# Band and content products in three strips of 32 tokens, opening loads on two queues, an alternated first iteration and four banks in the last

## The chip, the core and the metric

The kernel runs on one core of a Trainium2 chip. TensorE multiplies, VectorE (DVE), ScalarE (ACT) and GpSimd (POOL) do the elementwise work, SyncE (SP) issues most transfers. The metric is the time of one execution on the device in microseconds. Before the change it is 417.55 us, the median of three runs (417.31 to 419.71).

## The reference

A small vision tower. 32 images of 64x64x3 are cut into patches of 8, 16 and 32 pixels, each size is projected to 192 columns, and a class token is put ahead: 85 tokens an image. Then comes attention with 8 heads and relative positions, and a feed-forward block with gelu:

```python
content = jnp.einsum('bhtk,bhsk->bhts', q + r_w_bias[None, :, None, :], k)
r_k = (pos_emb @ Wrk).reshape(2 * t - 1, H, K)
rel = jnp.einsum('bhtk,rhk->bhtr', q + r_r_bias[None, :, None, :], r_k)
rel = relative_shift(rel)
attn = jax.nn.softmax(content + rel, axis=-1)
out = jnp.einsum('bhts,bhsv->bhtv', attn, v)
...
h = h + attn_out
h = h + ffn(_layernorm(h))      # 192 -> 768, gelu, 768 -> 192
```

Queries and keys have 64 columns a head, values 96. The relative product has 2 x 85 - 1 = 169 columns a token, of which token t uses the 85 that begin at 84 - t.

## The kernel before

Four images make a quad of 340 tokens; eight quads run through eight iterations. An iteration has eight slots, two for each image (an even and an odd half of the heads). In an even slot TensorE makes, for one image, the weighted sum of an earlier one (`weighted_values`, L856, 24 pieces of 32 columns), the band of a later one (`rel`, `bands`, L782 and L784), then the content scores (`content`, L826). Between them the tables `PLAN`, `PLAN_FIRST` and `PLAN_LAST` put the dense products: query and key of the next quad (`qk`, L758), values (`v`, L772), output projection of the quad before (`wo`, L870), x2 transposes (L881), `up` (L896) and `down` (L909). Transposes of the probabilities (L838) follow two slots behind their scores.

The **band** is the part of the relative product that a token needs. Rows 0 to 42 of an image are multiplied with one window of 127 columns of `p_sb`, rows 43 to 84 with another, 43 columns further left; the first with 64 columns of weights in rows 0 to 63 of the bank, the second with 42 in rows 64 to 105. VectorE adds the bias part (L1163, 106 x 508) into one of two buffers, SP writes it to DRAM (`store_band`, L524 and L526, 4 transfers an image), and reads it back with a pitch one shorter, which does the shift (`load_band`, L536). VectorE then adds it to the scores (L1176), takes the maximum (L1184), subtracts it (L1186); ScalarE takes the exponential (L991), VectorE the sum and reciprocal (L1195, L1197), POOL normalizes (L647), TensorE transposes (L838), ScalarE copies (L1000).

All of an fp32 product is two records of TensorE, a weight load and a pass each. The dense products of `qk`, `v` and `up` are five passes of rounded fp32 with high and low parts.

**Queues.** Every engine works its program in the order written. SP's order is that of `move_values` (L514, values into attention layout, 12 transfers a quad), `store_band`, `load_band`, `load_quad` and `store_quad`. **Banks.** Dense products and bands share four PSUM banks, dealt by `bank_table`: in the first iteration all four in turn, later two for `xt`, `qk`, `v` and `rel` and two for `wo`, `x2t`, `up` and `down`, in the tail all four.

**Opening.** SP issues all loads. TensorE projects 19 tiles of tokens (L715): two fine, four mid, one large, twelve fine. A few idle products (L686) are put between them. ScalarE issues the writes of the first seven and reads them back as `h_in`.

## Time and profile before

| | us |
|---|---|
| median of three runs | 417.55 |
| profiled execution | 417.65 |
| its span in the profile | 415.9 |
| TensorE busy | 396.3 (95%) |
| VectorE busy | 263.0 (63%) |
| ScalarE busy | 176.4 (42%) |
| POOL busy | 91.9 (22%) |
| transfers, mean rate | 107 GB/s |

The span is what the profile shows, from the first to the last instruction; the execution's own time is 1.75 us longer. Busy times of matmuls overlap their neighbours' ends, so a TensorE that is shown busy all the time can still have short gaps. PEclk is the share of the full 2.4 GHz that was granted.

### The profile page before, as it was taken

To read this page: it belongs to the slowest core of one execution; us is meant where nothing else is said; L and a number is where in the kernel's file an instruction comes from. 1 tells how busy PE (TensorE), PEld (TensorE's weight loads), DVE (VectorE), ACT (ScalarE), POOL (GpSimd) and SP (SyncE) were. 2 spreads that over 40 slices of the span, in tenths; PEclk is the share of its full clock that TensorE was granted. 3 is DMA by queue.
4 is the path that set the end of the run, shared out by engine and by line. 5 is a ranking of instruction groups with operands and counts; after the bars stand their busy time and mean duration, and the time that the engine had idled before them with its cause. 6 is when DMAs were issued, how large, how long until landed. Compare 5 with 4: busy or idle time off the path is not lost.

```text
span 415.9 us, 12394 instructions
## 1 busy us (share of the span) xinstructions
PE 396.3 (95%) x5014; PEld 362.8 (87%) x5014; DVE 263.0 (63%) x678; ACT 176.4 (42%) x356; POOL 91.9 (22%) x124
## 2 busy tenths in 40 slices
PE   7999998869999999999999999999999999969896
PEld 4998997759999999999999999999999998869786
DVE  0126578875749675786759674967497757863521
ACT  0111455523482347334653366234823474236431
POOL 3041542410223122311212031202231222221200
PEclk9999999998999999999999999999999999989999
DMA  7986765552534244422344144405342344410000
GB/s 243 410 210 190 257 145 126 139 128 52 125 94 105 57 106 100 110 67 59 99 116 105 31 122 104 103 24 132 93 100 57 82 97 103 92 33 9 10 18 25
DMA packets 43976, 44.48 MB, mean 107 GB/s; under 512 B 27040, under 2 KB 35760, under 8 KB 43920
## 3 DMA queue, kind: packets, MB, share of 16 engines
q1 hardware_dynamic: 42432, 42.72, 39.1%
q10 hardware_dynamic: 1456, 0.95, 0.8%
q8 instruction: 40, 0.66, 0.6%
q14 instruction: 16, 0.13, 0.1%
q0 software_dynamic: 32, 0.02, 0.1%
HBM read 20.11 MB, written 15.23 MB: 85 GB/s over the span
## 4 chain that ended last, share of the span: by engine, by line
PE 75%; DVE 8%; DMA 6%; SPq 5%; issue 3%; ACT 2%; POOLq 0%; POOL 0%; DVEq 0%; ACTq 0%
PE work_ps L758 11%; PE work_ps L909 11%; PE work_ps L896 9%; PE work_ps L870 9%; PE work_ps L772 9%; PE ot_ps L856 6%; PE s_ps L826 4%; PE pt_ps L838 4%; DMA hid<-in_pix_fine 4%; PE work_ps L784 3%; PE work_ps L782 2%; SPq L514 2%; PE work_ps L715 2%; DMA r_scratch<-arena_r 2%; DVE shifted L1186 1%
## 5 line engine op out<-in xcount | busy, mean ns | idle before, releaser
L647 POOL TENSOR_TENSOR arena_p<-arena_p,precip 85x340 f32<-85x340 f32 x64 | 48.1, 752 | 222.6 <-DVE precip L1197 222.6
L1195 DVE TENSOR_REDUCE psums<-arena_p 85x4 f32<-85x340 f32 x64 | 31.4, 491 | 43.9 <-ACT arena_p L991 43.7
L991 ACT ACTIVATE arena_p<-shifted 85x340 f32<-85x340 f32 x64 | 30.5, 486 | 66.6 <-DVE shifted L1186 66.5
L909 PE MATMUL work_ps<-w_out,hid 128*114 128x192 f32 (+1 forms) x288 | 53.0, 336 | 3.3 <-DVE x_lo L1222 2.6
L1163 DVE TENSOR_TENSOR arena_r<-work_ps,rel_bias 106x508 f32<-106x508 f32 x64 | 40.7, 678 | 19.6 <-PE work_ps L784 17.7
L870 PE MATMUL work_ps<-w_o,arena_o 128*114 128x192 f32 (+1 forms) x288 | 51.2, 327 | 1.3 <-ACT arena_o L1009 1.3
L909 PEld LDWEIGHTS work_ps<-w_out,hid 128*114 128x114 f32 (+1 forms) x288 | 47.1, 182 | 4.7 <-DVE x_lo L1222 2.9
L870 PEld LDWEIGHTS work_ps<-w_o,arena_o 128*114 128x114 f32 (+1 forms) x288 | 46.0, 178 | 1.7 <-issue 1.6
L1000 ACT COPY arena_p<-pt_ps 85x340 f32<-85x340 f32 x64 | 27.9, 437 | 44.6 <-PE pt_ps L838 44.0
L1186 DVE TENSOR_TENSOR shifted<-st_sb,smax 85x340 f32<-85x340 f32 x64 | 36.1, 564 | 2.2
L856 PE MATMUL ot_ps<-arena_p,arena_v 85*32 85x85 f32 x1536 | 35.1, 238 | 1.6 <-ACT arena_p L1000 1.6
L782 PE MATMUL work_ps<-p_sb,q_sb 64*64 64x127 f32 x512 | 34.7, 274 | 1.5 <-ACT q_sb L973 1.5
L856 PEld LDWEIGHTS ot_ps<-arena_p,arena_v 85*32 85x32 f32 x1536 | 28.8, 109 | 7.8 <-issue 4.0
L784 PE MATMUL work_ps<-p_sb,q_sb 64*42 64x127 f32 x512 | 34.2, 272 | 0.0
L838 PE MATMUL pt_ps<-ident,arena_p 85*85 85x85 f32 x256 | 31.3, 244 | 1.4 <-ACT arena_p L1000 0.7
L782 PEld LDWEIGHTS work_ps<-p_sb,q_sb 64*64 64x64 f32 x512 | 27.4, 132 | 5.6 <-issue 2.3
L1184 DVE TENSOR_REDUCE smax<-st_sb 85x4 f32<-85x340 f32 x64 | 31.4, 491 | 0.2
L1019 ACT ACTIVATE hid<-work_ps,b_in 128x340 f32<-128x340 f32 x48 | 26.1, 544 | 12.3 <-PE work_ps L896 12.3
L838 PEld LDWEIGHTS pt_ps<-ident,arena_p 85*85 85x85 f32 x256 | 27.6, 154 | 4.2 <-POOL arena_p L647 1.4
L982 ACT COPY v_tiles<-work_ps 114x384 f32<-114x384 f32 (+1 forms) x48 | 22.2, 475 | 19.2 <-PE work_ps L772 19.2
L1176 DVE TENSOR_TENSOR st_sb<-s_ps,arena_r 85x340 f32<-85x340 f32 x64 | 29.6, 503 | 1.0 <-DMA arena_r<-r_scratch 1.0
L973 ACT ACTIVATE q_sb<-work_ps,rw_bias 128x340 f32<-128x340 f32 x32 | 17.4, 544 | 28.0 <-PE work_ps L758 28.0
(126 smaller groups left out, 808.9 us busy)
## 6 DMA issues: line engine op xcount, KB each, us to landing
r_scratch<-arena_r SPq DMA_DIRECT2D x64, 127.0 KB
arena_r<-r_scratch SPq DMA_DIRECT2D x32, 212.5 KB
arena_v<-v_tiles SPq DMA_DIRECT2D x16, 240.0 KB
arena_v<-in_w SPq DMA_DIRECT2D x4, 576.0 KB, 9.7
arena_v<-v_tiles SPq DMA_DIRECT2D x16, 144.0 KB
arena_r<-in_pix SPq DMA_DIRECT2D x4, 384.0 KB, 7.2
r_scratch<-arena_r SPq DMA_DIRECT2D x32, 43.7 KB
out_h<-y_sb SPq DMA_DIRECT2D x16, 85.5 KB
```

The source lines that it names most:

```text
L647: nc.gpsimd.tensor_tensor(probn[:, buf], prob[:, buf], precip[:, buf].unsqueeze(2).to_broadcast([T, HH, T]), ALU.mult).then_inc(probn_done, 1)
L758: last = nc.tensor.matmul(bank[:, 0:NT], w[:, c:c + 128], x[:, :], start=(p == 0), stop=(p == len(passes_of) - 1))
L772: last = nc.tensor.matmul(bank[0:rows, 0:HH * VD], x[:, tok], w[:, c:c + HH * VD], start=(i == 0), stop=(i == len(passes_of) - 1))
L782: nc.tensor.matmul(banks[half][0:LATE_AT, w:w + RW], early(rows, hh), p_sb[rows, hh, T - EARLY_T:T - EARLY_T + RW], start=True, stop=True)
L784: yield half, nc.tensor.matmul(banks[half][LATE_AT:LATE_AT + LATE_T, w:w + RW], late(rows, hh), p_sb[rows, hh, 0:RW], start=True, stop=True)
L838: last = nc.tensor.transpose(pt_ps[0:T, hh * T:(hh + 1) * T], probn[:, buf, hh, :], ident[0:T, 0:T])
L856: last = nc.tensor.matmul(ot_ps[row:row + 32, c * T:(c + 1) * T], v_sb[0:T, par, img, 2 * hh + half, v0:v0 + 32], pt_sb[:, buf, hh, :], st ...
L870: last = nc.tensor.matmul(bank[0:rows, 0:D], ot_sb[:, c, t0:t0 + rows], w_o[:, c, :], start=(c == 0), stop=(c == OC - 1))
L896: last = nc.tensor.matmul(bank[:, 0:NT], w[:, c:c + 128], x[:, :], start=(i == 0), stop=(i == len(passes_of) - 1))
L909: last = nc.tensor.matmul(bank[0:rows, 0:D], hid[:, m, t0:t0 + rows], w_out[:, m, :], start=(m == 0), stop=(m == MH - 1))
L1163: nc.vector.tensor_tensor(raw_sb[0:LATE_AT + LATE_T, n % RAW_RING, :, half, :], ps[0:LATE_AT + LATE_T, 0:HH * RW].rearrange("p (h w) -> p ...
L1186: nc.vector.tensor_tensor(shifted[:, half], st_sb[:, half], smax[:, half].unsqueeze(2).to_broadcast([T, HH, T]), ALU.subtract).then_inc(sh ...
```

## The change

**Strips.** The 85 tokens are cut into strips of 32, 32 and 21. Band and content products are made strip by strip, each with at most 32 columns of weights, in rows 0, 32 and 64 of the bank. A strip needs a window of 116 columns of `p_sb`, which gets 11 columns of zeros ahead (a memset on POOL). The band's sum becomes 85 x 464; its stores stay four an image. **Opening.** ScalarE's queue now issues the first fine pixels, the coarse pixels and the bias, SP's the weights; the next fine pixels are loaded ahead of the weights of query and key; two idle products become one. Rounding of the first group of weights stands behind the writes of the first seven tiles, that of the third right behind the last `qk` of the prologue; POOL splits the third group ahead of quad 1's norm. **First iteration.** `qk` and `v` of quad 1 move up about a slot, and SP alternates the moves of its values with its bands. **Last iteration.** The four banks are dealt in turn there too, and the first `down` waits for each block of `hid` by itself.

```diff
@@ -67,15 +67,15 @@
 HALVES = 2 * G
 HT = HH * T
 RWIN = 2 * T - 1
-EARLY_T = -(-T // 2)
-LATE_T = T - EARLY_T
-RW = T + EARLY_T - 1
+STRIP = 32
+STRIPS = [(t0, min(STRIP, T - t0)) for t0 in range(0, T, STRIP)]
+RW = T + STRIP - 1
+RPAD = len(STRIPS) * STRIP - T
 RROW = H * RW
-RPITCH = RROW + EARLY_T
-LATE_AT = 64
-R_WRITES = whole_sixteens(0, EARLY_T), whole_sixteens(EARLY_T, T)
+RPITCH = RROW + STRIP
+R_WRITES = [part for t0, rows in STRIPS for part in whole_sixteens(t0, t0 + rows)]
 R_READS = whole_sixteens(0, T)
-RAW_LANDED, REL_LANDED = 16 * sum(map(len, R_WRITES)), 16 * len(R_READS)
+RAW_LANDED, REL_LANDED = 16 * len(R_WRITES), 16 * len(R_READS)
 REL_RING, RAW_RING = 4, 2
 OQ = OC // 2 * 4
 QM = H * KD // 128
@@ -137,12 +137,12 @@
     (7, 2): [("down", 2)],
 }
 PLAN_FIRST = {
-    (0, 0): [("qk", 0), ("qk", 1)],
-    (1, 0): [("qk", 2), ("qk", 3)],
-    (2, 0): [("qk", 4), ("qk", 5)],
-    (3, 0): [("qk", 6), ("qk", 7)],
-    (4, 0): [("v", 0)],
-    (5, 0): [("v", 1), ("bias", 0)],
+    (0, 0): [("qk", 0), ("qk", 1), ("qk", 2)],
+    (1, 0): [("qk", 3), ("qk", 4)],
+    (2, 0): [("qk", 5), ("qk", 6), ("qk", 7)],
+    (3, 0): [("v", 0)],
+    (4, 0): [("v", 1)],
+    (5, 0): [("bias", 0)],
     (6, 0): [("v", 2)],
     (6, 1): [("norm1", 0)],
     (7, 0): [("norm1", 1)],
@@ -229,7 +229,7 @@
     for q, item in product_order():
         if q in (None, 0):
             ring = tuple(range(BANKS))
-        elif q == NQ:
+        elif q >= NQ - 1:
             ring = POST_BANKS + PRE_BANKS
         else:
             ring = PRE_BANKS if item[0] in ("xt", "qk", "v", "rel") else POST_BANKS
...
@@ -360,10 +360,10 @@
         h_dram = nc.dram_tensor("h_scratch", (B, T, D), F32, kind="Internal").ap()
         h_rows = h_dram.rearrange("b t d -> (b t) d")
         r_dram = nc.dram_tensor("r_scratch", (B, T * RPITCH), F32, kind="Internal").ap()
-        late_row = EARLY_T * RPITCH - (T - EARLY_T)
-        r_early = r_dram[:, 0:EARLY_T * RPITCH].rearrange("b (t w) -> b t w", w=RPITCH)[:, :, 0:RROW]
-        r_late = r_dram[:, late_row:late_row + LATE_T * RPITCH].rearrange("b (t w) -> b t w", w=RPITCH)[:, :, 0:RROW]
-        r_skewed = r_dram[:, EARLY_T - 1:EARLY_T - 1 + T * (RPITCH - 1)].rearrange(
+        strip_rows = [t0 * RPITCH - t0 for t0, _ in STRIPS]
+        r_strips = [r_dram[:, a:a + rows * RPITCH].rearrange("b (t w) -> b t w", w=RPITCH)[:, :, 0:RROW]
+                    for a, (_, rows) in zip(strip_rows, STRIPS)]
+        r_skewed = r_dram[:, STRIP - 1:STRIP - 1 + T * (RPITCH - 1)].rearrange(
             "b (t w) -> b t w", w=RPITCH - 1)[:, :, 0:RROW].rearrange("b t (n w) -> b t n w", n=H)[:, :, :, 0:T]
         out_rows = out.rearrange("b t d -> (b t) d")
 
@@ -473,16 +473,11 @@
                 sp.dma_start(w_b_raw(c0, c1), ins["w_b"][:, c0:c1]).then_inc(ld[name], 16)
 
             sp.dma_start(w_tok0, ins["w0"]).then_inc(ld["w0"], 16)
-            sp.dma_start(pix_early[:, :, 0:G * FINE], ins["pix_fine"][:, :, 0:G * FINE]).then_inc(ld["fine0"], 16)
             sp.dma_start(w_tok1, ins["w1"]).then_inc(ld["w1"], 16)
-            sp.dma_start(pix[:, 0], ins["pix"][:, 0]).then_inc(ld["pix0"], 16)
-            sp.dma_start(b_tok[:, :, :], ins["b_tok"]).then_inc(ld["btok"], 16)
-            for sub in range(1, SUB):
-                sp.dma_start(pix[:, sub], ins["pix"][:, sub]).then_inc(ld[f"pix{sub}"], 16)
             for sub in range(SUB):
                 sp.dma_start(w_tok2[:, sub], ins["w2"][:, sub]).then_inc(ld[f"w2{sub}"], 16)
+            sp.dma_start(pix_early[:, :, G * FINE:], ins["pix_fine"][:, :, G * FINE:EARLY * FINE]).then_inc(ld["fine"], 16)
             load_weights("qk", WQ, WV)
-            sp.dma_start(pix_early[:, :, G * FINE:], ins["pix_fine"][:, :, G * FINE:EARLY * FINE]).then_inc(ld["fine"], 16)
             sp.dma_start(pix_late, ins["pix_fine"][:, :, EARLY * FINE:]).then_inc(ld["late"], 16)
             sp.dma_start(w_rk, ins["w_rk"]).then_inc(ld["rk"], 16)
             sp.dma_start(windows, ins["windows"]).then_inc(ld["rk"], 16)
@@ -520,11 +515,9 @@
                 for half in range(2):
                     evacuated(sp, "rel", q, img, half)
                 raw = raw_sb[:, n % RAW_RING].rearrange("p h s w -> p (h s w)")
-                for a, b in R_WRITES[0]:
-                    sp.dma_start(r_early[n, a:b], raw[a:b]).then_inc(raw_wr[n % RAW_RING], 16)
-                for a, b in R_WRITES[1]:
-                    sp.dma_start(r_late[n, a - EARLY_T:b - EARLY_T],
-                                 raw[LATE_AT + a - EARLY_T:LATE_AT + b - EARLY_T]).then_inc(raw_wr[n % RAW_RING], 16)
+                for a, b in R_WRITES:
+                    strip, row = divmod(a, STRIP)
+                    sp.dma_start(r_strips[strip][n, row:row + b - a], raw[a:b]).then_inc(raw_wr[n % RAW_RING], 16)
 
             def load_band(q, img):
 
@@ -581,7 +574,15 @@
                     skew(q, 3)
                 if q + 2 < NQ:
                     load_quad(q + 2, q % 2)
-                if q + 1 < NQ:
+                if q == 0:
+                    move_values(1, 1, (0,))
+                    store_band(1, 0)
+                    move_values(1, 1, (1,))
+                    load_band(1, 0)
+                    store_band(1, 1)
+                    move_values(1, 1, (2,))
+                    load_band(1, 1)
+                elif q + 1 < NQ:
                     move_values(q + 1, (q + 1) % 2, range(len(TILES)))
                     skew(q + 1, 0)
                     skew(q + 1, 1)
...
@@ -673,8 +675,8 @@
             split(1)
             pool.wait_ge(ld["const"], 32)
             bias(0, 0, 0)
+            split(2)
             work["norm1"](1, 1, 0)
-            split(2)
             passes(iteration, tail)
 
 
@@ -689,7 +691,7 @@
             keep_streaming(3)
             for i, (kind, t) in enumerate(TOK_TILES):
                 if i == 2:
-                    keep_streaming(2)
+                    keep_streaming(1)
                 if i == 0:
                     pe.wait_ge(ld["w0"], 16)
                     pe.wait_ge(ld["fine0"], 16)
@@ -773,23 +775,23 @@
                                                 start=(i == 0), stop=(i == len(passes_of) - 1))
                     last.then_inc(full, 1)
 
-            def bands(banks, early, late):
+            def bands(banks, columns):
 
                 for hh in range(HH):
                     for half in range(2):
                         rows = slice(KD * half, KD * half + KD)
                         w = hh * RW
-                        nc.tensor.matmul(banks[half][0:LATE_AT, w:w + RW], early(rows, hh),
-                                         p_sb[rows, hh, T - EARLY_T:T - EARLY_T + RW], start=True, stop=True)
-                        yield half, nc.tensor.matmul(banks[half][LATE_AT:LATE_AT + LATE_T, w:w + RW], late(rows, hh),
-                                                     p_sb[rows, hh, 0:RW], start=True, stop=True)
+                        for t0, n in STRIPS:
+                            at = RPAD + T - STRIP - t0
+                            last = nc.tensor.matmul(banks[half][t0:t0 + n, w:w + RW], columns(rows, hh, t0, n),
+                                                    p_sb[rows, hh, at:at + RW], start=True, stop=True)
+                        yield half, last
 
             def bias_bands():
 
                 pe.wait_ge(p_done, 2)
                 pe.wait_ge(bias_cols_done, 1)
-                for half, product in bands((s_ps[0], ot_ps), lambda rows, hh: bias_cols[rows, hh, :],
-                                           lambda rows, hh: bias_cols[rows, hh, 0:LATE_T]):
+                for half, product in bands((s_ps[0], ot_ps), lambda rows, hh, t0, n: bias_cols[rows, hh, 0:n]):
                     last = product
                 last.then_inc(rel_bias_full, 1)
 
...
@@ -823,8 +823,11 @@
                 for hh in range(HH):
                     for half in range(2):
                         p = KD * half
-                        last = nc.tensor.matmul(s_ps[half][0:T, hh * T:(hh + 1) * T], q_sb[p:p + KD, par, hh, tok],
-                                                k_sb[p:p + KD, par, hh, tok], start=True, stop=True)
+                        for t0, n in STRIPS:
+                            first = img * T + t0
+                            last = nc.tensor.matmul(s_ps[half][t0:t0 + n, hh * T:(hh + 1) * T],
+                                                    q_sb[p:p + KD, par, hh, first:first + n],
+                                                    k_sb[p:p + KD, par, hh, tok], start=True, stop=True)
                         if hh == HH - 1:
                             last.then_inc(st_full[half], 1)
 
@@ -902,10 +905,12 @@
                 bank, full = take("down", q, j)
                 if q == 0 and j == 0:
                     pe.wait_ge(ld["out"], 16)
-                if j == 0:
+                if j == 0 and q < NQ - 1:
                     for m in range(MH):
                         evacuated(pe, "up", q, m)
                 for m in range(MH):
+                    if j == 0 and q == NQ - 1:
+                        evacuated(pe, "up", q, m)
                     last = nc.tensor.matmul(bank[0:rows, 0:D], hid[:, m, t0:t0 + rows], w_out[:, m, :],
                                             start=(m == 0), stop=(m == MH - 1))
                 last.then_inc(full, 1)
@@ -1059,11 +1064,15 @@
                 nc.scalar.copy(w_hi[:, c0:c1], w_a_raw[:, c0:c1]).then_inc(w_hi_done, 1)
                 nc.scalar.copy(w_bhi[:, c0:c1], w_b_raw(c0, c1)).then_inc(w_hi_done, 1)
 
+            act.dma_start(pix_early[:, :, 0:G * FINE], ins["pix_fine"][:, :, 0:G * FINE]).then_inc(ld["fine0"], 16)
+            act.dma_start(pix[:, 0], ins["pix"][:, 0]).then_inc(ld["pix0"], 16)
+            act.dma_start(b_tok[:, :, :], ins["b_tok"]).then_inc(ld["btok"], 16)
+            for sub in range(1, SUB):
+                act.dma_start(pix[:, sub], ins["pix"][:, sub]).then_inc(ld[f"pix{sub}"], 16)
+
             for i, (kind, t) in enumerate(TOK_TILES):
                 if i == REST:
                     break
-                if i == LARGE:
-                    round_weights(0)
                 act.wait_ge(tok_add, i + 1)
                 size = TOK_SIZE[kind]
                 rows = h_dram[:, FIRST_TOKEN[size]:FIRST_TOKEN[size] + GRIDS[size] ** 2, :]
@@ -1078,6 +1087,7 @@
                 for Y in range(2):
                     act.dma_start(rows[Y], tok_sb[64 * Y:64 * Y + 64, i, :]).then_inc(coarse_wr, 16)
 
+            round_weights(0)
             act.wait_ge(coarse_wr, COARSE_WRITES * 16)
             act.wait_ge(first_wr, FIRST_WRITES * 16)
             act.wait_ge(cls_wr, 16)
...
@@ -1096,7 +1106,8 @@
                     work[kind](q, q, n)
                 if (kind, n) == ("qk", 3):
                     round_weights(1)
-            round_weights(2)
+                if (kind, n) == ("qk", 7):
+                    round_weights(2)
             act.wait_ge(ld["bin"], 16)
             passes(iteration, tail)
 
@@ -1160,9 +1171,9 @@
                     ps, free = filled(dve, "rel", q, img, half)
                     if n == 0:
                         dve.wait_ge(rel_bias_done, half + 1)
-                    nc.vector.tensor_tensor(raw_sb[0:LATE_AT + LATE_T, n % RAW_RING, :, half, :],
-                                            ps[0:LATE_AT + LATE_T, 0:HH * RW].rearrange("p (h w) -> p h w", h=HH),
-                                            rel_bias[0:LATE_AT + LATE_T, half], ALU.add).then_inc(free, 1)
+                    nc.vector.tensor_tensor(raw_sb[0:T, n % RAW_RING, :, half, :],
+                                            ps[0:T, 0:HH * RW].rearrange("p (h w) -> p h w", h=HH),
+                                            rel_bias[0:T, half], ALU.add).then_inc(free, 1)
 
             def scores_add(where):
 
```

TensorE, slot 0 of the first iteration, where an image's band products meet its content products. `work_ps` is a band's bank, `s_ps` the scores'; the shapes are weight columns x moving columns. Before:

```order
156 L782 MATMUL work_ps<-p_sb,q_sb 64x127
157 L784 MATMUL work_ps<-p_sb,q_sb 42x127
158 L782 MATMUL work_ps<-p_sb,q_sb 64x127
159 L784 MATMUL work_ps<-p_sb,q_sb 42x127
160 L826 MATMUL s_ps<-k_sb,q_sb 85x85 x8
161 L758 MATMUL work_ps<-x_hi,w_hi 128x340
```

Now:

```order
156 L786 MATMUL work_ps<-p_sb,q_sb 32x116 x2
157 L786 MATMUL work_ps<-p_sb,q_sb 21x116
158 L786 MATMUL work_ps<-p_sb,q_sb 32x116 x2
159 L786 MATMUL work_ps<-p_sb,q_sb 21x116
160 L828 MATMUL s_ps<-k_sb,q_sb 32x85 x2
161 L828 MATMUL s_ps<-k_sb,q_sb 21x85
```

Sixteen band products become 24 and eight content products become 24, all of one form.

SP, in the first iteration, behind the load of quad 2: the twelve moves of quad 1's values (`arena_v<-v_tiles`) and its first band's store and load. Before:

```order
72 L514 DMA arena_v<-v_tiles 48x768
73 L514 DMA arena_v<-v_tiles 10x768
74 L514 DMA arena_v<-v_tiles 16x768
75 L514 DMA arena_v<-v_tiles 11x768
76 L514 DMA arena_v<-v_tiles 80x768
77 L514 DMA arena_v<-v_tiles 5x768
78 L524 DMA r_scratch<-arena_r 32x1016
79 L524 DMA r_scratch<-arena_r 11x1016
80 L526 DMA r_scratch<-arena_r 32x1016
81 L526 DMA r_scratch<-arena_r 10x1016
82 L536 DMA arena_r<-r_scratch 80x8x85
83 L536 DMA arena_r<-r_scratch 5x8x85
```

Now:

```order
60 L509 DMA arena_v<-v_tiles 16x768
61 L509 DMA arena_v<-v_tiles 13x768
62 L520 DMA r_scratch<-arena_r 32x928 x2
63 L520 DMA r_scratch<-arena_r 16x928
64 L520 DMA r_scratch<-arena_r 5x928
65 L509 DMA arena_v<-v_tiles 48x768
66 L509 DMA arena_v<-v_tiles 8x768
67 L509 DMA arena_v<-v_tiles 48x768
68 L509 DMA arena_v<-v_tiles 10x768
69 L529 DMA arena_r<-r_scratch 80x8x85
70 L529 DMA arena_r<-r_scratch 5x8x85
```

The store stood behind twelve moves and now stands behind four; the load stands behind eight.

## Rows read from the trace of the kernel before

**Rows 1.** The page, busy us (share of the span) xinstructions.

```profile
PE 396.3 (95%) x5014; PEld 362.8 (87%) x5014; DVE 263.0 (63%) x678; ACT 176.4 (42%) x356; POOL 91.9 (22%) x124
```

**Rows 2.** Stretches: window, us; busy of PE, PEld, DVE, ACT, POOL; PEclk; DMA share; GB/s.

```profile
114.00:154.00 40.00, 40.00 (x496) 37.37 (x494) 28.62 (x76) 19.14 (x40) 9.45 (x13) 1.00 0.37 86
92.00:96.00 4.00, 3.02 (x12) 2.93 (x13) 3.00 (x8) 1.03 (x2) 0.75 (x1) 0.72 0.57 144
370.00:374.00 4.00, 3.29 (x11) 3.21 (x12) 2.17 (x5) 1.28 (x2) 0.21 (x1) 0.57 0.01 4
```

**Rows 3.** Timeline of TensorE, one image: start us, us, engine, line, operation, tiles, shapes, count.

```profile
188.24 1.10 PE L856 MATMUL ot_ps<-arena_p,arena_v 85*32 85x85 f32 x48
189.26 0.32 PE L782 MATMUL work_ps<-p_sb,q_sb 64*64 64x127 f32 x1
...
189.52 0.28 PE L784 MATMUL work_ps<-p_sb,q_sb 64*42 64x127 f32 x2
...
189.63 0.28 PE L784 MATMUL work_ps<-p_sb,q_sb 64*42 64x127 f32 x2
...
190.09 0.27 PE L782 MATMUL work_ps<-p_sb,q_sb 64*64 64x127 f32 x1
190.29 0.84 PE L826 MATMUL s_ps<-k_sb,q_sb 64*85 64x85 f32 x16
191.06 0.53 PE L838 MATMUL pt_ps<-ident,arena_p 85*85 85x85 f32 x4
```

**Rows 4.** Records of L826 and L856 there: ns min/median/max, first and last start.

```profile
L826 PE MATMUL s_ps<-k_sb,q_sb x16: 236/236/302, 190.3 to 190.9; 64*85 64x85 f32 x16
...
L856 PE MATMUL ot_ps<-arena_p,arena_v x48: 234/237/261, 188.2 to 189.1; 85*32 85x85 f32 x48
```

**Rows 5.** Timeline of SP's queue in the first iteration, issues only.

```profile
74.33 8.44 SPq L514 DMA_DIRECT2D arena_v<-v_tiles  x12
...
87.05 0.78 SPq L536 DMA_DIRECT2D arena_r<-r_scratch  x2
```

**Rows 6.** Timeline of VectorE there; in brackets idle time before and its releaser.

```profile
68.74 1.26 DVE L1163 TENSOR_TENSOR arena_r<-work_ps,rel_bias 106x508 f32<-106x508 f32 x2
...
87.05 1.28 DVE L1163 TENSOR_TENSOR arena_r<-work_ps,rel_bias 106x508 f32<-106x508 f32 x2 [1.88 <-DMA r_scratch<-arena_r]
...
89.98 0.93 DVE L1176 TENSOR_TENSOR st_sb<-s_ps,arena_r 85x340 f32<-85x340 f32 x2 [1.03 <-DMA arena_r<-r_scratch]
```

**Rows 7.** Timeline of TensorE, start of the second iteration.

```profile
92.98 0.42 PE L758 MATMUL work_ps<-x_hi,w_hi 128*128 128x340 f32 x1 [1.77 <-DVE x_lo L1146]
```

**Rows 8.** Chain that ended last: start us, us, what; second and fourth iteration.

```profile
92.98 5.78 PE work_ps L758 x25
...
182.95 4.23 PE work_ps L758 x25
```

**Rows 9.** Timeline in the last iteration: down, the split of x2, up.

```profile
370.69 0.51 DVE L1222 TENSOR_TENSOR x_b<-work_ps,x_b 64x340 fp32r<-64x340 f32 x1
370.71 3.64 PE L909 MATMUL work_ps<-w_out,hid 128*112 128x192 f32 x12 [2.62 <-DVE x_lo L1222]
...
375.01 0.32 PE L896 MATMUL work_ps<-x_b,w_bhi 128*128 128x340 f32 x1
```

**Rows 10.** Timeline of TensorE at the end.

```profile
406.19 0.31 PE L896 MATMUL work_ps<-x_b,w_blo 128*128 128x340 f32 x1
407.22 6.08 PE L909 MATMUL work_ps<-w_out,hid 128*114 128x192 f32 x36 [0.73 <-ACT hid L1019]
```

**Rows 11.** Opening: SP's and TensorE's timeline; last, the load's KB, us to landing.

```profile
10.70 0.60 SPq L486 DMA_DIRECT2D arena_r<-in_pix_fine  x1
...
26.23 2.22 PE L715 MATMUL work_ps<-k_sb,hid 96*128 96x192 f32 x12 [0.59 <-DMA hid<-in_pix_fine]
...
29.59 2.76 PE L715 MATMUL work_ps<-k_sb,arena_r 96*128 96x192 f32 x16
...
arena_r<-in_pix_fine SPq DMA_DIRECT2D x1, 864.0 KB, 18.0
```

19 lines of the change are left out of this document (9 added, 10 removed).

## The prediction, made before the changed kernel had run

> **What bounds the kernel now.** I read the shares of busy time first, then the busy time by stretches, then the timelines of the places that the change touches. TensorE is busy 396.3 us, 95% of the span [rows 1]. In the stretches one sees where that means something: between 114 and 154 it is busy for all of the 40 us at the full granted clock, VectorE for 28.62 and ScalarE for 19.14 [rows 2]. The six middle iterations are thus bounded by TensorE itself, and a product made shorter there comes off the end. It is otherwise in three places: the opening, the passage from the first iteration to the second (about 84 to 93), and the last iteration (from 343). In two of them the clock also sinks: 0.72 granted over 92 to 96 and 0.57 over 370 to 374, means over the two levels of 2.4 and 1.2 GHz, each behind a stretch in which TensorE had stood [rows 2].
>
> **Term 1: band and content products in a middle iteration.** An image's eight band steps (four heads times two passes of an fp32 product, each step four products side by side) begin at 189.26, its content products at 190.29 and the transposes behind them at 191.06: 1.03 and 0.77 us, 1.80 together [rows 3]. A band step takes 0.11 (189.52 to 189.63) for 127 columns. With 116 columns it should take 0.11 x 116/127 = 0.100. Now six products run side by side where four did, and in content six where two did. What shows that narrow ones overlap is the weighted sum, with pieces of 32 rows: 48 records last 1.10, each 0.237, so their starts spread over 0.86 [rows 3, 4], which is 0.018 a record, or 0.077 for a step of four with 85 columns. Content moves the same 85 columns, so I take 0.077 for its step of six too.
> Between the last band product (190.09) and the first content product (190.29) lie 0.20, not the 0.11 of a step, and content's own starts spread over 0.84 - 0.236 = 0.60 for seven steps, not 0.54 [rows 3, 4]. So about 0.15 is lost where the one form of product gives way to the other. After the change both have the same form (64 rows by 32 columns), and I let this loss go. The losses at the entry of the band and at the exit of content stay.
> The Trainium skill, TensorEngine Tiling (Array Packing), section Key Properties, says that changing the tiling mode drains TensorE. By that rule the 0.15 is a drain, and it goes. Were it something else, this term would be 23 x 0.08 = 1.8 us instead of what follows.
> New time of an image: band 1.03 - 7 x 0.01 - 0.10 = 0.86, content 0.77 - 0.06 = 0.71, so 1.57 against 1.80: 0.23 less. Of 24 images in the middle iterations the first lies ahead of the stretch that TensorE bounds: 23 x 0.23 = **5.3 us**. From below, the price of six at once is no worse than the weighted sum's 0.018 a record: 96 records make 1.73, plus 0.15 at entry and exit, 1.88, which is 0.08 an image lost. Both ends go into the range; I take the overlap, because the pieces of one step start within hundredths there, and the step is as long as its columns.
>
> **Term 2: from the first iteration to the second.** SP now issues twelve value moves in 8.44 us from 74.33, and only then, at 82.8, stores the first band of quad 1, whose raw sum VectorE had ready at 70.0 (68.74 + 1.26); the read back is issued at 87.05 [rows 5, 6]. VectorE, free at 85.17 (87.05 - 1.88), waits for that store (it needs the buffer) and 1.03 for the read; the scores are added only from 89.98 [rows 6]. Behind that stands TensorE, which waits 1.77 for x_lo ahead of 92.98 [rows 7]. After the change four moves (0.70 each) come ahead of the store: 74.3 + 2.8 = 77.1, four issues (0.39 each, from 0.78 for two) to 78.7, four moves to 81.5, read issued to 82.3. With the 2.9 us from issue to landing that 87.05 to 89.98 shows, the band is there at 84.9 or so. VectorE gets to it, after the band add and a sum (1.28 + 0.66), at 85.17 + 1.94 = 87.1 at the latest: no wait is left. That is 1.88 + 1.03 = 2.9 us. The added bands are 464 wide, not 508, which saves VectorE 0.1 an image, 0.4 over four. The value tile that is made a slot earlier lets an exponential start about 0.5 sooner: 3.8 in all. VectorE becomes what is late there, not TensorE.
> The clock: the 25 query and key products behind 92.98 take 5.78, where they take 4.23 at full clock [rows 8], so 1.55. Since tiles are made sooner and the chain over VectorE is not, TensorE stands earlier (77 to 80) instead; I count 1.0 of the 1.55. Term 2: **4.8 us**, bounds 2 and 6.5.
>
> **Term 3: the last iteration.** The held product (twelve records of down) starts at 370.71 after 2.62 of waiting for x_lo: its bank is one of two, and the transposes for up hold both. It runs at the low clock, and the fourth pass of up follows at 375.01 [rows 9]. With four banks it runs while VectorE still splits x, which ends at 370.69 + 0.51 = 371.2 [rows 9]. Up's fourth pass needs just that, so it comes at 371.3: 3.7 sooner. From there to the end gelu and its successors follow TensorE.
> At the very end the last pass of up starts at 406.19 and the first down at 407.22 (0.73 idle for hid) [rows 10]: 1.03, where a pass takes 4.23/25 = 0.17 [rows 8]. Waiting block by block, down starts at once and reaches the sixth block ten records (10 x 6.08/36 = 1.7 us) later, when it has long been there: 0.86. The slots ahead of 370 are set by VectorE, which saves 0.2 on two bands. Term 3: 3.7 + 0.9 + 0.2 = **4.8 us**, bounds 2.5 and 5.5. A band now takes its two banks from the ring that down uses, and can wait for down's evacuation; that wait lies beside VectorE's own queue, which comes to the band later still, so I cost it at nothing. Without that cover it would eat into the 0.2.
>
> **Term 4: the opening.** TensorE stands 0.59 for the fine pixels ahead of 26.23 [rows 11]; moving their load ahead of the weights for query and key takes that away. Issued on two queues, the first loads start sooner, but weights and pixels then share the engines, and both are needed for the first mid product. The late pixels, issued at 10.70 and landed 18.0 us later, so at 28.7, were used from 29.59 [rows 11]: TensorE can gain only 0.9 before it meets them, unless they come sooner too. I take **0.8 us**, bounds -0.5 and 2. On POOL the split of the third group of weights now stands ahead of the norm of quad 1, which delays that quad's transposes; in return POOL no longer splits beside VectorE's first softmax steps. I set the two against each other at nothing; if the delay finds no such return, it falls into this term's upper bound. SP's stores are still four an image, so its queue is no shorter for the narrower band.
>
> **Sum.** 5.3 + 4.8 + 4.8 + 0.8 = 15.7. The profiled execution took 417.65 (span 415.9 and 1.75 around it): 417.65 - 15.7 = 401.95, so **402 us**. The median of the three runs is 417.55, a tenth below it. Its own range is 398 to 406.
>
> **Rivals.**
> *Six at once run no denser than the weighted sum.* For it speaks that no row shows more than four side by side; against it, that four start within hundredths. Term 1 becomes -23 x 0.08 = -1.8: 417.65 - 10.4 + 1.8 = 409. Chance 0.12.
> *The first iteration stays as slow*, because the softmax chain over VectorE, ScalarE and POOL, not the band, is what is late, or the clock falls in its new gap. For it speaks that VectorE is busy most of that time; against it, its two waits, which name the band's DMAs. Term 2 is 1: 405.8. Chance 0.15.
> *The opening does not do what it says*: two queues share the same bandwidth and the coarse pixels come later than now, by a microsecond: 404. Chance 0.05.
> *Slower: the start of a product becomes the bound.* An image has 96 records in band and content, where it had 48. If each needed the 0.032 that a band record takes now (1.03/32), an image would take 3.1 us and the kernel 417.65 - 10.4 + 23 x 1.3 = 437. It decides from 0.023 a record, where the loss eats the other 10.4 us. Against it stands the weighted sum's 0.018. Chance 0.03.
> The Trainium skill, TensorE: Matmul & The Clock Gate, in the section on the 56 ns, has a floor of about 25 ns from start to start however few the columns. By it an image takes 2.4 us and the kernel 421; the 0.018 over 48 records speaks against the rule here, and I leave it within that 0.03.
>
> **Range and chances.** The forecast with its own range has 0.65. To hold eight in ten, the range takes in the first three rivals: 397.5 to 409.5. A measurement of this kernel can tell about 1% (4.2 us) from no change. All cases but the last lie more than that below: faster 0.94, within 1% 0.03, slower 0.03.
>
> **What would show it.** Band and content of a middle image in 1.57 us, with a step of 0.077 in content and no longer gap between the two (wrong: steps of 0.11). A middle iteration shorter by 4 x 0.23 = 0.9 us. No wait of VectorE for r_scratch around 85. The first scores of quad 1 added before 87.5. Full clock near 94 and 370, or a low stretch near 80 instead. In the last iteration, down next to the x2 transposes with no wait for x_lo. At the end, up and down 0.2 apart. The forecast is wrong if content's step grows with the number of pieces, or if the band was never the last thing awaited.

## The result, and the profile after

The changed kernel takes 412.72 us (median of 15 runs, 411.47 to 415.86), the kernel before 417.55 (15 runs, 415.85 to 420.42): a ratio of 0.989, 95% interval 0.9864 to 0.9917. It is faster by 1.1%, where 402 us, 3.7%, had been forecast, and it lies outside the range of 397.5 to 409.5. The profiled execution took 412.7, of which the span is 410.7, against 415.9 before.

Where the 5.2 us of span come from can be read at four marks on TensorE: the first transposes of xn for quad 1, the first weighted sum of the second and of the last iteration, and the end.

| stretch | before, us | after, us | gain | forecast |
|---|---|---|---|---|
| start to quad 1's transposes (term 4) | 54.07 | 57.68 | -3.6 | 0.8 |
| to the second iteration (term 2) | 45.74 | 41.10 | 4.6 | 4.8 |
| the middle iterations (term 1) | 242.62 | 241.54 | 1.1 | 5.3 |
| last iteration and tail (term 3) | 73.47 | 70.38 | 3.1 | 4.8 |

**The middle iterations.** First the timeline of TensorE after the change, one image inside an iteration and one at the head of an iteration, as in [rows 3]; then its records around a content group that stalls.

```profile
188.08 1.00 PE L786 MATMUL work_ps<-p_sb,q_sb 64*32 64x116 f32 x48
188.89 0.81 PE L828 MATMUL s_ps<-k_sb,q_sb 64*32 64x85 f32 x48
189.64 0.53 PE L841 MATMUL pt_ps<-ident,arena_p 85*85 85x85 f32 x4
...
174.87 1.00 PE L786 MATMUL work_ps<-p_sb,q_sb 64*32 64x116 f32 x48
176.01 0.81 PE L828 MATMUL s_ps<-k_sb,q_sb 64*32 64x85 f32 x48
...
232.54 0.81 PE L828 MATMUL s_ps<-k_sb,q_sb 64*32 64x85 f32 x48
233.89 0.31 PE L841 MATMUL pt_ps<-ident,arena_p 85*85 85x85 f32 x1 [0.54 <-issue]
```

The first image does what was forecast: band 188.08 to 188.89, content to 189.64, 1.56 together. At the head of an iteration band to content is 1.14 instead of 0.82. And in some images, such as the one at 232.54, TensorE stops behind or inside the content products for nothing that another engine does ("issue"). One such stop stands outside the content products, in the last iteration's first weighted sums; the second row is the same place in c1_waits, a variant below:

```profile
350.99 0.64 PE L859 MATMUL ot_ps<-arena_p,arena_v 85*32 85x85 f32 x21 [0.94 <-issue]
...
347.07 1.10 PE L864 MATMUL ot_ps<-arena_p,arena_v 85*32 85x85 f32 x48
```

**The opening.** The timeline of TensorE:

```profile
9.08 2.12 PE L717 MATMUL work_ps<-k_sb,arena_r 128*128 128x192 f32 x12
13.44 3.90 PE L717 MATMUL work_ps<-k_sb,arena_r 128*128 128x192 f32 x12 [2.23 <-DMA arena_r<-in_pix]
```

And the stretch from 10 to 20 us (columns as in [rows 2]; the last three are the granted clock, the DMA share and GB/s):

```profile
10.00:20.00 10.00, 7.76 (x38) 7.47 (x37) 1.60 (x5) 0.00 (x0) 0.00 (x0) 0.83 1.03 376
```

TensorE stands 2.23 us for pixels ahead of 13.44. The four pixel loads land 11.8 us after their issue by the median (before: 7.2), and the clock is at the lower of its two levels for a part of those 10 us, where it was full throughout before. The 0.59 us for the fine pixels [rows 11] is gone. Later GpSimd's split of the third weight group (51.87 to 55.5) holds the norm of quad 1 back, and VectorE waits for it. The timelines of the two:

```profile
55.48 0.20 POOL L632 TENSOR_TENSOR ln_rstd<-ln_mv,eps 128x3 f32<-128x3 f32 x1
...
56.66 0.96 DVE L1140 TENSOR_SCALAR xn<-h_in,ln_mv,ln_rstd 114x192 f32<-114x192 f32 x3 [2.92 <-POOL ln_rstd L634]
```

In return a subtraction of VectorE that ran beside the split in the kernel before no longer does. The first row is of the kernel before, the second of the changed one:

```profile
58.84 1.41 DVE L1186 TENSOR_TENSOR shifted<-st_sb,smax 85x340 f32<-85x340 f32 x1
...
62.33 0.51 DVE L1197 TENSOR_TENSOR shifted<-st_sb,smax 85x340 f32<-85x340 f32 x1
```

**First to second iteration.** SP's queue and VectorE, to be read against [rows 5, 6]:

```profile
76.95 2.80 SPq L509 DMA_DIRECT2D arena_v<-v_tiles  x4
79.86 1.74 SPq L520 DMA_DIRECT2D r_scratch<-arena_r  x4
81.69 2.68 SPq L509 DMA_DIRECT2D arena_v<-v_tiles  x4
84.49 0.92 SPq L529 DMA_DIRECT2D arena_r<-r_scratch  x2
...
88.07 1.18 DVE L1174 TENSOR_TENSOR arena_r<-work_ps,rel_bias 85x464 f32<-85x464 f32 x2
...
89.80 0.93 DVE L1187 TENSOR_TENSOR st_sb<-s_ps,arena_r 85x340 f32<-85x340 f32 x2
```

Neither the added band nor the scores have a wait in brackets any more; both had one. The scores are added at 89.80, 0.18 sooner than before although this stretch began 3.6 later.

**The last iteration.** The held down products, and the end, against [rows 9, 10]:

```profile
367.23 2.11 PE L914 MATMUL work_ps<-w_out,hid 128*112 128x192 f32 x12
370.35 0.42 PE L899 MATMUL work_ps<-x_lo,w_hi 128*128 128x340 f32 x1 [0.36 <-DVE x_lo L1233]
...
402.00 0.31 PE L899 MATMUL work_ps<-x_b,w_blo 128*128 128x340 f32 x1
402.15 6.01 PE L914 MATMUL work_ps<-w_out,hid 128*114 128x192 f32 x36
```

Down stands directly behind the transposes, at full clock, and at the end up and down are 0.15 apart instead of 1.03.

### The profile page after: what moved, and what is told of

It is laid out like the page before. It is cut to its first block, busy times and chain, and to the rows that moved or that the text cites. A ratio compares the mean times of both kernels' runs of the same rounds, so it can differ in the third digit from the quotient of the medians.

```text
span 410.7 us, 15493 instructions
## 1 busy us (share of the span) xinstructions
PE 391.6 (95%) x6564; PEld 358.9 (87%) x6564; DVE 258.6 (63%) x678; ACT 176.8 (43%) x356; POOL 91.9 (22%) x125
## 4 chain that ended last, share of the span: by engine, by line
PE 80%; issue 6%; DVE 5%; POOL 3%; DMA 3%; ACT 2%; ACTq 0%; POOLq 0%; DVEq 0%
PE work_ps L760 12%; PE work_ps L873 11%; PE work_ps L914 10%; PE work_ps L899 8%; PE work_ps L774 7%; PE ot_ps L859 7%; PE work_ps L786 6%; PE s_ps L828 5%; PE pt_ps L841 5%; PE work_ps L717 4%; DMA arena_r<-in_pix 3%; PE work_ps L745 1%; POOL w_blo L616 1%; PE work_ps L884 1%; PE ot_ps L717 1%
## 5 line engine op out<-in xcount | busy, mean ns | idle before, releaser
L914 PE MATMUL work_ps<-w_out,hid 128*114 128x192 f32 (+1 forms) x288 | 51.3, 329 | 0.1
L1174 DVE TENSOR_TENSOR arena_r<-work_ps,rel_bias 85x464 f32<-85x464 f32 x64 | 37.6, 629 | 17.4 <-PE work_ps L786 17.3
L914 PEld LDWEIGHTS work_ps<-w_out,hid 128*114 128x114 f32 (+1 forms) x288 | 45.8, 178 | 1.3 <-issue 0.9
L1197 DVE TENSOR_TENSOR shifted<-st_sb,smax 85x340 f32<-85x340 f32 x64 | 35.2, 550 | 2.2
L786 PE MATMUL work_ps<-p_sb,q_sb 64*32 64x116 f32 (+1 forms) x1536 | 32.8, 266 | 0.8 <-issue 0.8
L1024 ACT ACTIVATE hid<-work_ps,b_in 128x340 f32<-128x340 f32 x48 | 26.2, 546 | 11.8 <-PE work_ps L899 11.8
L786 PEld LDWEIGHTS work_ps<-p_sb,q_sb 64*32 64x32 f32 (+1 forms) x1536 | 24.9, 105 | 4.9 <-issue 1.5
L828 PE MATMUL s_ps<-k_sb,q_sb 64*32 64x85 f32 (+1 forms) x1536 | 27.1, 238 | 1.5 <-issue 0.7
## 6 DMA issues: line engine op xcount, KB each, us to landing
arena_r<-in_pix ACTq DMA_DIRECT2D x4, 384.0 KB, 11.8
```

The costliest lines, as they stand in the source:

```text
L786: last = nc.tensor.matmul(banks[half][t0:t0 + n, w:w + RW], columns(rows, hh, t0, n), p_sb[rows, hh, at:at + RW], start=True, stop=True)
L828: last = nc.tensor.matmul(s_ps[half][t0:t0 + n, hh * T:(hh + 1) * T], q_sb[p:p + KD, par, hh, first:first + n], k_sb[p:p + KD, par, hh, to ...
L914: last = nc.tensor.matmul(bank[0:rows, 0:D], hid[:, m, t0:t0 + rows], w_out[:, m, :], start=(m == 0), stop=(m == MH - 1))
L1174: nc.vector.tensor_tensor(raw_sb[0:T, n % RAW_RING, :, half, :], ps[0:T, 0:HH * RW].rearrange("p (h w) -> p h w", h=HH), rel_bias[0:T, hal ...
L1197: nc.vector.tensor_tensor(shifted[:, half], st_sb[:, half], smax[:, half].unsqueeze(2).to_broadcast([T, HH, T]), ALU.subtract).then_inc(sh ...
```

## The experiments

Three questions: what swallows the 4.2 us missing in the middle iterations; what the opening costs and through which of its parts; and what the parts of terms 2 and 3 are worth. Times are medians. An iteration is the time between the first xn transposes of two quads; a clean one is one without a sporadic stop.

### The changed kernel again, and without redundant waits

The changed kernel once more, measured together with the variants c1_waits, c1_pool and c1_content_whole:

> The changed kernel as it is, for the others of this call to be read against: 0.989 of the kernel before, about 412.7 us by the median of its runs, span about 410.7.

414.13 us (0.9919, 0.9893 to 0.9946). Its iterations are 43.64, 43.62, 44.64 and 43.67 us; in the first profile the same four are 43.64, 43.63, 44.65 and 43.86. The slow one is the same, and three of the four stops behind or in content products stand at the same instructions in both profiles. The fourth (at 308.9 us in the first profile) is missing in the second. So the places belong to the program; whether a place stops can differ between executions.

```
-  for i in range(2 * QM): evacuated(pe, "qk", q, i)          # content, first image: 8 waits
+  one wait for each of the two banks, on its highest count
-  for i in range(0, 2 * QM, 2): evacuated(pe, "qk", q, i)    # band, every image: 4 waits
+  the same four, at image 0 only
```

> TensorE's redundant waits are gone: the content products of an iteration's first image wait once for each of the two banks (the highest count) instead of eight times, and the band waits for the query copies only at a quad's first image. Theory (the stalls come from TensorE's sequencer, which has lost its lead over the array, so that waits that are already met are seen as gaps): the gap of 0.46 us between band and content at the head of each of five middle iterations falls to about 0.1, 1.7 us in all; the span is 1.5 to 2.5 us shorter than that of the changed kernel, time about 410.9. Rival (the gap belongs to the array or to instruction supply and only shows there): 0, time 412.7, the gap stays at 0.4 or moves into the content.

409.88 us (0.9825, 0.9794 to 0.9855), 4.2 below the changed kernel measured together with it; span 407.5. Head of an iteration in this run:

```profile
174.11 1.00 PE L786 MATMUL work_ps<-p_sb,q_sb 64*32 64x116 f32 x48
174.93 0.81 PE L833 MATMUL s_ps<-k_sb,q_sb 64*32 64x85 f32 x48
```

0.82 again, as inside an iteration: the gap between the last band and the first content record is 0.077 where it was 0.394. In the changed kernel five instructions that only wait for a semaphore run in TensorE's sequencer from 175.48 to 175.91, 0.106 to 0.111 us apart; the last band product starts at 175.62 and the first content product only at 176.01. The theory holds for the gap. By the gaps of the changed kernel's profile the waits cost 0.38 us at one head, 0.32 at four and 0.29 at the last, 1.9 in all. The heads do not explain the rest of the saving. From quad 1's to quad 3's transposes this run is 0.9 to 1.3 us shorter than the two profiles of the changed kernel, one or two heads among it (0.4 to 0.7); what else it is stays open. From the last quad's transposes to the end it is 1.3 to 1.5 us shorter; the stop of 0.94 us in the weighted sum (1.22 in the second profile) is gone there. The edit also takes some 70 instructions out ahead of that place, and the section on the stops shows that this alone can move one. c1_content_whole below, which keeps the waits and has no stop there, is within 0.2 us of this run from the last iteration's first weighted sum to the end (69.3 against 69.1; the changed kernel takes 70.4 and 70.7).

The same edit in the kernel before:

> The kernel before the change, with TensorE's redundant waits taken out in the same way as in c1_waits. Theory (before, the sequencer led the array by more than those waits take, so they were hidden; it is the denser products that exposed them): the gap between band and content at an iteration's head is as at the other images already, nothing is gained in the middle iterations, in all 0 to 0.7 us, 417.2. Rival (they cost there too): 1.5 to 3 us, 415.

417.84 us, where the kernel before took 417.1 beside it (ratio 1.0, 0.9969 to 1.0031), middle iterations 44.20 as before. The waits cost nothing there: what the sequencer had in lead covered them. They became expensive only when the array's work between them shrank.

### Which half of the new form pays

Content whole again, the band in strips:

```
-  for t0, n in STRIPS: matmul(s_ps[half][t0:t0 + n, ...], q_sb[..., first:first + n], k_sb[...])
+  matmul(s_ps[half][0:T, ...], q_sb[..., tok], k_sb[...])
```

> The band in three strips, the content as eight whole products of 85 rows as before the change. Content then takes about 0.89 us an image instead of 0.74 (as the eight records of before), and a form change between strip and whole products stands once more per image. Theory A (number of instructions sets the lead of the sequencer and with it the stalls): the 16 fewer products an image give the stalls at the head of an iteration and the sporadic ones back, 3 to 4 us, against 23 times 0.15 to 0.25 us lost: net between 0 and 1.5 us faster than the changed kernel, about 412. Theory B (stalls have nothing to do with the count): 3.5 to 5.8 us slower than the changed kernel, 416 to 418.

413.84 us (0.992, 0.9889 to 0.9951), no different from the changed kernel. All four middle iterations take 44.03 to 44.06: no sporadic stop at all. The gap at an iteration's head is 0.39 here too. An image inside an iteration:

```profile
188.12 1.00 PE L786 MATMUL work_ps<-p_sb,q_sb 64*32 64x116 f32 x48
189.06 0.84 PE L826 MATMUL s_ps<-k_sb,q_sb 64*85 64x85 f32 x16
189.83 0.38 PE L838 MATMUL pt_ps<-ident,arena_p 85*85 85x85 f32 x2
```

1.71 instead of 1.56. The gap from band to content is 0.189, with strips in both 0.072. The kernel before, with only its content in strips (the same lines, the other way round):

> The kernel before the change with the content alone in strips of 32 tokens; its band stays in tiles of 64 and 42 rows. c1_content_whole showed 0.14 us an image between content in strips and whole, of which 0.117 is the gap between the last band and the first content record. If that gap is the change of form between 32-row strips and whole products, it stays here (64-row tiles to 32-row strips is a change too) and the content gains 0.03 us an image at most: iterations of 44.1 us and 417 in all. If the content gains by itself, iterations are 43.7 us and the time 414 to 415.

418.61 us (1.0034, 1.0006 to 1.0061); iterations 44.18 to 44.21, exactly those of before; its gap from band to content is still 0.20 and content takes 0.76, where it took 0.77. Its timeline:

```profile
188.12 0.83 PE L829 MATMUL s_ps<-k_sb,q_sb 64*32 64x85 f32 x48
188.88 0.53 PE L842 MATMUL pt_ps<-ident,arena_p 85*85 85x85 f32 x4
```

So content in strips gains nothing beside a band of 64-row tiles, the band alone 0.15 an iteration, both together 0.57 (44.20 to 43.64), all with the redundant waits in. With the waits out the band alone gains 0.38 (w_whole, at the end of the experiments) and both together 0.88 (43.32 in w_open); content alone was not tried without them. About half of an image's gain is the gap where the forms change, which is there unless both have the same form.

### The sporadic stops

Ten stops of 0.2 to 0.9 us stand inside or behind content products in the changed kernel, in c1_waits and in w_open below. I numbered TensorE's instructions (weight loads, products and waits, in order of start). They lie at 3520, 7617, 8385 and 10434 in the changed kernel, 2240, 3524, 4289 and 6336 in c1_waits, 3520 and 6336 in w_open: modulo 256 that is 192 to 196 each time (the expectation below counts nine, and 192 to 194). The stop in the changed kernel's weighted sum lies at 11969, modulo 256 193. The page's section on the queues shows the pieces: the instruction queue moved 52 packets of 16,384 bytes, where TensorE has 13,472 instructions, so about 64 bytes each and 256 to a packet. The kernel before has 10,374 instructions and 40 packets, c1_content_whole 11,424 and 44, b_content 12,422 and 48: each time the count divided by 256. The row, after the change (packets, MB, share of the engines):

```profile
q8 instruction: 52, 0.85, 0.9%
```

The test shifts all instructions by 116:

```
   keep_streaming(3)
+  for _ in range(29): matmul(pt_ps[:, 0:32], idle_data[:, 0:128], idle_data[:, 128:160])
```

> w_open with 29 products of 32 columns on idle data behind the first three idle products, where TensorE waits for its first load; nothing else. They put 116 instructions ahead of everything that follows. Theory (TensorE's instructions come in pieces of 256, and the array stands where the dense content products reach the 192nd of a piece before the next piece is there: all nine sporadic stalls in the changed kernel, c1_waits and w_open lie at an instruction whose number modulo 256 is 192 to 194): the stalls at 119.6 (0.9 us) and 196.7 us (0.46 us) are gone, and those that are there lie at other images, again at 192 to 194 modulo 256 by the new count, among the images at 98, 153, 173, 230, 251, 284, 304 us; total within 1 us of w_open, 407.7. Rival (the stalls belong to the place in the program or to what the other engines do then): they stay at 119.6 and 196.7 us.

421.08 us (1.0073, 1.0035 to 1.0111). The time is no measure of the shift: the small products take 0.166 us a record, 9.6 us in all, and they set the opening back by 10 us, which I had not expected. But the stops moved. Those of w_open at 119.6 and 196.7 us (3520, 6336) are gone; there are three others in content products, at instructions 6849, 9664 and 11712, modulo 256 193, 192 and 192. Only the second is at an image that the expectation lists. Outside content four more lie at 1728, 1985, 6081 and 11969, again 192 or 193, two of them of 1.5 us. The rival, that they belong to a place in the program, is out. The timeline of w_open at its stop at 119.6:

```profile
119.05 0.81 PE L838 MATMUL s_ps<-k_sb,q_sb 64*32 64x85 f32 x46
120.53 0.30 PE L838 MATMUL s_ps<-k_sb,q_sb 64*21 64x85 f32 x2 [0.68 <-issue]
```

Not every 192nd instruction in dense products stops the array (of fourteen in w_open's content groups two did). What decides is when the packet lands. In the changed kernel's trace the 13th packet of the instruction queue lands at 121.71 us, and TensorE goes on behind instruction 3520, which is 13 x 256 + 192, at 123.01; the 29th lands at 232.51 and TensorE goes on behind 7617 at 233.89; the 46th lands at 349.50 and it goes on in the weighted sum at 350.99. In the traces of all seventeen kernels there are 52 stops at such a place (idle time above 0.06 us, later than 60 us), and every one ends 1.2 to 1.9 us after the landing of its packet. Where TensorE comes to the place later than that, it does not stop: in the kernel before the shortest distance from a packet's landing to its place is 3.0 us, in b_waits 5.2, in w_whole 2.3, in c1_content_whole 1.4, and none of them has a stop. b_content, with its 12,422 instructions, has three, at 76.9, 84.2 and 350.3 us, none of them in the middle iterations.

So the supply of instructions is the cause, and density decides: 192 instructions of band and content pass in 1.56 us. Why a packet is fetched when it is, and so lands early or late, is not shown.

### The opening

Where nothing else is said, the base from here on is c1_waits (409.88). Loads as before:

```
-  act.dma_start(pix_early / pix / b_tok ...)      # ScalarE's queue, ahead of its tiles
+  sp.dma_start(...)                               # SP's queue, in the old order, fine pixels behind w_a, w_b
-  keep_streaming(1)
+  keep_streaming(2)
```

> Base is the changed kernel with TensorE's redundant waits taken out (409.9 us, span 407.5). On it the opening loads are put back on SP's queue in the order of before, with two idle products ahead of the second tile size instead of one. Theory (with weights on one queue and pixels on the other the pixels of the middle tiles land later, TensorE waits 2.0 to 2.2 us for them at 11 us and is held at a lower clock from 10 to 20 us): the first transposes start at 38.6 to 39.2 instead of 41.1 us, and the whole is 2 to 2.5 us shorter, about 407.6. Rival (the fine pixels become late again as before the change, 0.6 us, and the rounding of the first weights, which now stands behind the tiles, makes the query products wait): 1 us or less.

407.65 us (0.9763, 0.9727 to 0.9799). The first transposes stand at 38.59, as before the change, and the pixel loads land in 7.1 us. TensorE's timeline, without a wait, and the stretch from 10 to 20:

```profile
10.29 4.06 PE L722 MATMUL work_ps<-k_sb,arena_r 128*128 128x192 f32 x24
```

```profile
10.00:20.00 10.00, 10.00 (x62) 9.76 (x61) 2.05 (x6) 0.00 (x0) 0.00 (x0) 1.00 1.03 415
```

The rival is out: the fine pixels cost nothing. By the medians the gain over c1_waits is 2.2 us, and the two intervals just touch; the profiles carry the rest. In the eight profiles of kernels with two queues the first transposes lie between 40.2 and 42.7 us, in the eight others with one queue (w_shift left out) between 37.2 and 39.0.

### The third weight group, and SP's queue behind it

GpSimd's order alone undone, on the changed kernel:

```
-  split(2); norm1(1, 1, 0)
+  norm1(1, 1, 0); split(2)
```

> GpSimd's split of the third weight group goes back behind the second quad's first normalization step; nothing else. Theory (VectorE waits 2.92 us for ln_rstd behind that split at 55.5 us, and the transposes of quad 1 start 1.2 us later than they could): the transposes of quad 1 start at about 56.4 instead of 57.7 us, and the whole is 1.2 us shorter, about 411.5. Rival (TensorE goes on to other waits, values moved by SP or the rounding of the third group, and gives it back before the second iteration ends): 0 to 0.3 us.

416.78 us (0.9982, 0.9955 to 1.0008): slower than the changed kernel measured with it by 2.6, where both expectations had it faster or equal. The timelines of GpSimd and VectorE:

```profile
56.49 1.84 POOL L616 TENSOR_TENSOR w_lo<-arena_o,w_hi 128x768 fp32r<-128x768 f32 x1
...
56.55 3.96 DVE L1140 TENSOR_SCALAR xn<-h_in,ln_mv,ln_rstd 114x192 f32<-114x192 f32 x3 [1.25 <-POOL ln_rstd L634]
```

VectorE's wait is shorter (1.25 instead of 2.92), but its three xn operations take 3.96 us instead of 0.96, since they start at the same time as GpSimd's split: 1.3 us later in all. The mean hides how: the first two take 1.90 and 1.85 us and each ends 0.12 us after one of the split's two operations, the third takes 0.37. This run's opening was also 1.6 us later, ahead of the edit, which no edit of GpSimd's later order explains; only the 1.3 can be put down to it. With the rounding on ScalarE put back behind the prologue too, as before the change:

> Same base. Both moves of the third weight group are undone: ScalarE rounds it behind the prologue, and GpSimd splits it behind the second quad's normalization step. Theory (GpSimd's order costs VectorE 1.7 us at ln_rstd; in the run with GpSimd's order alone undone the three xn operations took 3.96 us instead of 0.96 beside the split, which this version avoids since the rounding comes later): xn takes 0.96 again, waits about 1.3, quad 1's transposes start 1.2 us sooner (56.4 instead of 57.7), the whole 1.2 us shorter, 408.7. Rival (the split now falls on the second quad's rows and scores on VectorE at 58 to 62 us, each of which stretches, and the gain is given back): 0, 409.9.

409.75 us (0.9805, 0.9779 to 0.9832), against 409.88. xn takes 0.96, waits 1.25, and quad 1's transposes stand at 56.52 instead of 57.68, 1.2 sooner as expected; and yet the whole is no shorter. As its rival said, a subtraction behind it is stretched (1.50 us at 61.20, 0.51 in c1_waits), so that VectorE's first sum of exponentials comes only 0.3 sooner; but the second iteration's first weighted sum still comes 1.0 sooner. In the profile that is lost in the last stretch of the table, which takes 71.0 us instead of 69.1: the clock is 0.60 from 344 to 348, and there is a stop at an instruction packet. Together with the old opening:

> The changed kernel with TensorE's redundant waits out, the opening loads on SP in the order of before, and the third weight group rounded and split as before (the sum of c1_waits, w_open and w_group3). Theory (the 1.2 us of the group are real at quad 1's transposes, and were lost in w_group3's profile only to the low clock of 344 to 348 us): quad 1's transposes at 54.0 instead of 55.2 us, time 406.5. Rival (the last iteration takes back what arrives early, as in w_group3 against c1_waits): 407.6, no different from w_open.

410.15 us (0.9808, 0.9761 to 0.9855), by the medians 2.5 slower than w_open though quad 1's transposes are 1.4 sooner (53.77). The two intervals overlap (its six executions lie between 405.9 and 411.8, those of w_open between 405.8 and 411.0), and the profile is of the slowest of the six. In it, from quad 1's transposes to the second iteration's first weighted sum is 4.4 us longer than in w_open, and the middle iterations 1.8, by their stops. The timelines of ScalarE and TensorE say where the 4.4 went:

```profile
69.77 0.86 ACT L997 COPY v_tiles<-work_ps 114x384 f32<-114x384 f32 x2 [3.30 <-DMA arena_v<-v_tiles]
...
71.11 1.10 PE L869 MATMUL ot_ps<-arena_p,arena_v 85*32 85x85 f32 x48 [2.74 <-ACT arena_p L1015]
```

ScalarE cannot overwrite v_tiles until SP's moves of the old values have landed, 3.30 us (1.23 in w_open); its exponentials and copies stand behind that, TensorE stops for 2.74, and its clock is 0.57 from 72 to 76 (full in w_open). In SP's queue the store of a band stands ahead of the last four moves, and takes 3.21 us from 61.19, since it waits for the band itself. So one exchange, tried on both kernels:

```
-  store_band(0, 2); move_values(0, 0, (2,)); load_band(0, 2)
+  move_values(0, 0, (2,)); store_band(0, 2); load_band(0, 2)
```

> w_open with one exchange on SP's queue in the opening: the moves of quad 0's third value tile stand ahead of the store of its third band. Theory (SP's queue sets when v_tiles is free again: ScalarE waits 1.23 us for that at 68.2 us in w_open, 3.30 us in best1): the moves end at 64 instead of 66.4 us, ScalarE's wait for arena_v<-v_tiles is gone, quad 2's transposes come 1 to 1.3 us sooner than in w_open; time 406.5. Rival (the band of image 2, now stored 2.8 us later, comes late for its scores at 70.9 us and VectorE waits for it instead): 407.7 or more, with a wait of VectorE for r_scratch.

On w_open: 407.34 us (0.9768, 0.9731 to 0.9804), no different, where 1.1 less was expected. The wait is gone, but quad 2's transposes come only 0.6 sooner, and so do the first transposes of all (38.05 instead of 38.59): the exchange gains nothing here.

> The same exchange in best1, where the third weight group is rounded and split as before. Theory (what took back the 1.2 us in best1 was ScalarE's 3.30 us wait for v_tiles, which kept the exponential and with it TensorE for 2.74 us and let the clock fall at 72 us): the wait falls below 1 us, TensorE has no stop at 68 us and full clock at 72 us, and the whole is 3 to 4 us shorter than best1, 406 to 407. Rival (the wait only moves to the band's load): as best1, 410.

On best1: 406.92 us (0.9746, 0.9707 to 0.9784), by the medians 3.2 less than best1 and the least of this study; the intervals of the two overlap by a little. ScalarE waits 0.16, TensorE has no stop near 68 and full clock at 72. The timelines of ScalarE and VectorE:

```profile
65.62 0.86 ACT L997 COPY v_tiles<-work_ps 114x384 f32<-114x384 f32 x2 [0.16 <-DMA arena_v<-v_tiles]
...
70.66 0.93 DVE L1190 TENSOR_TENSOR st_sb<-s_ps,arena_r 85x340 f32<-85x340 f32 x2 [1.42 <-DMA arena_r<-r_scratch]
```

The second row is the rival's part: the later band now costs VectorE 1.42 us. Against w_open it is 0.7 us less, within the intervals of both, so whether best3 is faster than w_open or best2 is not shown.

### The other parts of terms 2 and 3

Two banks for each ring in the last iteration again (`q == NQ` for `q >= NQ - 1`):

> Same base. The last iteration is given two banks for each ring again instead of four. The prediction put the four banks and the values' own waits at part of 3.7 us of the last iteration. If four banks are what takes the waits of the held down products and of the output projections away, the last iteration is 2 to 3.5 us longer, 412 to 413.5 us in all, and waits for evacuation stand at 345 to 370 us; if those waits come from VectorE's own queue whatever the banks, 0.5 us or less.

413.13 us (0.9905, 0.9876 to 0.9934): 3.3 more by the medians. Its profile is of the slowest of its four executions (415.77); there the last stretch takes 75.2 us instead of 69.1. The 2.63 us wait of the held down product is back, and with it half the clock, as the timeline and the stretch show:

```profile
368.22 4.18 PE L919 MATMUL work_ps<-w_out,hid 128*112 128x192 f32 x12 [2.63 <-DVE x_lo L1238]
```

```profile
368.00:372.00 4.00, 3.78 (x12) 3.67 (x13) 1.69 (x4) 0.79 (x2) 0.00 (x0) 0.50 0.00 0
```

SP's alternation of moves and bands in the first iteration undone:

> Same base. Only SP's order in the first iteration is undone: the twelve value moves of quad 1 ahead of both its band stores and loads. If SP's queue is what made VectorE wait for r_scratch and then for the skewed band (1.88 and 1.03 us in the kernel before), both waits are back, the first scores of quad 1 are added near 91 instead of 89.8 us, and the whole is 2 to 3.8 us longer, 412 to 413.7. Rival (the products of quad 1 moved earlier in the plan already give the band its lead, the SP order is worth nothing): 0.5 us or less.

409.7 us (0.984, 0.9798 to 0.9881), no different from 409.88 by the medians. In its profile VectorE waits 1.66 us for the band's read back ahead of 90.48, but the other wait, 1.88 for the store [rows 6], does not come back. The stretch from quad 1's to quad 3's transposes takes 78.5 us, against 76.5 to 77.4 in four others with the new order and the waits out (c1_waits, w_open, w_group3, w_banks); but its opening was 0.9 shorter. By that stretch the order is worth 1 to 2 us of term 2's 4.6, an estimate from one profile; the medians do not confirm it, and the rest (the plan that makes tiles a slot earlier, the narrower band) was not tried alone.

Finally w_open with whole content products:

> w_open with the content as eight whole products, the band in strips. Theory (strips pay in the content only by the form change that they save, 0.14 us an image, and cost it back in part by stalls at instruction 192 of a piece, 0.2 to 0.3 us an iteration): middle iterations of 43.85 us each, without one sporadic stall, against 43.53 on average in w_open; time 408.8. Rival (fewer instructions also let the sequencer lead again, and what is left of the other gaps goes too): 43.5 or less, 407.

407.93 us (0.9764, 0.9725 to 0.9803), no different from w_open. Its middle iterations are 43.86, 43.80, 43.83 and 43.82, all clean and as forecast to 0.03; those of w_open 43.32, 43.84, 43.61 and 43.34. What strips in the content win by the form, 0.5 an iteration at best, they lose for more than a third to the supply of instructions.

## Why the prediction fell short

**Term 1 (5.3 forecast, 1.1 measured) is the first step that failed.** Its sizes were right in the sum: band and content 1.56 us (1.57 forecast), clean iterations of 43.32 once the redundant waits are out (43.28 by the forecast of 4 x 0.23). That the sum fits so closely is in part luck: the band takes 0.82 (0.86 forecast), content 0.74 (0.71), and the two misses cancel. The loss of 0.15 where the forms change does go, by 0.13. The Trainium skill, TensorEngine Tiling (Array Packing), section Key Properties, says that a change of tiling mode drains TensorE; the gap of 0.19 to 0.20 with either half undone, 0.072 with neither, agrees. What the term left out is the sequencer. I counted only what the array does with 96 records instead of 48 and not what feeds it: 0.32 us at each iteration's head, from waits that had been covered by the sequencer's lead and were to be seen nowhere in the trace of before except as instructions that cost nothing; and stops where TensorE reaches the 192nd instruction of a packet before that packet has landed for 1.2 us, about 1 us in the slowest iteration. In the profile five heads make 1.6 and the stops 1.9 of the 4.2 us that are missing; 0.7 stays open. The page of before had the packets in view, 40 for 10,374 instructions, though no stop. The rival that came nearest, that the start of a product becomes the bound, had the right engine and the wrong part of it; of its two prices neither holds, since a record of the content takes 0.74/48 = 0.015 us. The Trainium skill, TensorE: Matmul & The Clock Gate, section Wait — 56ns, not 53.3ns?, has a floor of about 25 ns from start to start; over 48 records of 32-column tiles this trace shows 15 to 17.

**Term 4 (0.8 forecast, -3.6 measured) failed as well**, beyond its lower bound of -0.5, and its rival (a microsecond later, chance 0.05) was too small and too rarely held. The prediction said that weights and pixels share the engines and then priced that at a gain. The row that it lacked is the landing of the middle pixels (7.2 us before, 11.8 after): they needed to be early, and with the second queue weights that nobody waited for yet went out beside them. The Trainium skill, Trainium Kernel Development and Optimization, section Key Constraints, says that issuing from several queues saves only issue time since all run on the same 16 engines; the share of the engines here is 1.03 for 10 to 20 us with one queue as with two, which agrees. A stop of 2.2 us then cost more than itself, by the lower clock: w_open gives back 2.5. The other 1.1 us is the third group's split ahead of the norm (16.55 from the first transposes to quad 1's, 15.48 before). The prediction set that against the return of a split no longer beside VectorE's softmax. The return is real, 0.9 us on one subtraction (1.41 to 0.51), but it falls behind this mark, and w_group3, which gives it up, still begins the second iteration 1.0 sooner: it does not make up for the delay there. What the delay costs the whole is not shown, since w_group3 and c1_waits take the same by their medians. The last 0.8 is the gain that was forecast: the 0.59 wait for the fine pixels went, into a longer one.

**Term 2 (4.8 forecast, 4.6 measured) came out by its number**, and its signs with it: both waits gone, scores at 86.2 if the 3.6 us of the opening are taken off (87.5 forecast at the latest), the low clock moved from 92 to 84. Its mechanism is shown only in part: it puts both waits down to SP's order, and with the old order back (w_sp) one of them returns, 1.66 us. How much of the 4.6 is SP's order rests on that one profile.

**Term 3 (4.8 forecast, 3.1 measured) was right in mechanism and too large.** The bank ring is worth 3.3 by w_banks (3.7 forecast) and the tail 0.9 (0.86). Of the missing 1.7, 1.3 is the supply of instructions again, and one head's waits: the last stretch takes 70.4 us with the stop of 0.94 in its weighted sum, 70.7 with one of 1.22 (c1_again), and 69.1 to 69.3 in the seven profiles with four banks and no such stop (c1_waits, w_open, w_sp, best1, best2, w_whole, c1_content_whole).

Together: the forecast of 402 and the measured 412.7 lie 10.7 apart. The loads make 2.5 of that, the third group 1.1, the gain in the opening that did not come 0.8, the redundant waits 1.9 and the stops at instruction packets about 2.9 (1.9 in the middle iterations, 0.94 in the last): 9.2. Term 2's 0.2 and some 1.3 that no experiment names are left. This sum is worked out from single profiles, not measured as one.

## What to carry to other kernels

When products are cut smaller so that the array runs them side by side, count the instructions too: each wait that was free under the sequencer's lead, and each piece of 256 instructions, can become the bound where the array is densest. Take out waits that an earlier or a higher one implies before such a change, and change neighbouring groups of products to the same form together: here content alone gained nothing, the band alone 0.15 us of the 0.57 an iteration (0.38 of 0.88 with the waits out). When an edit adds or takes out instructions, part of what it seems to gain or lose can be a stop that has moved. A load put on a second queue is not sooner for that; ask which bytes are awaited first, and leave the others behind them.

## What the runs showed of the hardware

- A wait on a semaphore that is already met takes TensorE's sequencer 0.106 us (five in a row from 175.48, changed kernel), and is seen only when it has no lead: 0 in the kernel before, 0.32 us a head in the changed one.
- TensorE's instructions arrive in packets of 16 KB, 256 each. TensorE did not pass the 192nd to 196th instruction behind a multiple of 256 sooner than 1.2 us after the packet of that number had landed, in any of the seventeen traces; 52 stops, up to 1.5 us long (w_shift), end 1.2 to 1.9 us after a landing. They moved with the numbering.
- GpSimd's elementwise work beside VectorE's stretches some operations of VectorE: two xn operations from 0.37 to 1.90 and 1.85 us (c1_pool), a subtraction between SBUF tiles from 0.51 to 1.50 (w_group3), while additions that read PSUM kept their 1.19 and 0.92 for two and a maximum over an SBUF tile its 0.49. The Trainium skill, Trainium Architecture — The Big Picture, section What this means for kernel authors, says that VectorE and GpSimd contend for one pair of ports by an exclusive lock. The traces agree: the stretched operations end 0.12 us (c1_pool, both) and 0.37 us (w_group3) after GpSimd's, however long they had been running.
- Products of 32 columns on a full 128 x 128 tile took 0.166 us a record at a mean granted clock of 0.66 (w_shift, 6.5 to 16.1 us), against 0.43 for 512 columns at full clock (w_open, four records from 8.56 to 10.29 us): no cheap filler.
